# Router logits in 32-column tiles, a later global weight fold, and the last expert pairs' additions on VectorE

**Trace summary.** The page is one execution under the profiler, slowest core; times in us unless marked ns, Lnnn a source line. Parts: engine busy times, 40 slices in busy tenths (PEclk is TensorE's granted clock), DMA queues, the critical chain, the costliest instruction groups (busy, mean ns, idle before and its releaser), DMA issues.

```text
span 1562.5 us, 37414 instructions
## 1 busy us (share of the span) xinstructions
PE 1454.0 (93%) x12648; PEld 1061.9 (68%) x12648; DVE 1201.0 (77%) x3471; ACT 907.1 (58%) x1919; POOL 729.8 (47%) x1123
## 2 busy tenths in 40 slices
PE   5799999999999999999999999999999846999992
PEld 3466777777777777777777777777777535777771
DVE  2576888878888888888888888888888653888874
ACT  3256677777676776777767777667776542222220
POOL 2113444445444444445545555554444340566666
PEclk9899999999999999999999999999999977999996
DMA  6889666666566677676766766665666304455540
GB/s 132 144 222 216 110 108 105 104 108 111 109 111 109 110 122 108 109 116 109 116 107 110 114 108 115 105 106 105 105 98 103 106 15 126 139 178 171 160 133 11
DMA packets 253709, 183.39 MB, mean 117 GB/s; under 512 B 29492, under 2 KB 252151, under 8 KB 253518
## 3 DMA queue, kind: packets, MB, share of 16 engines
q1 hardware_dynamic: 232414, 164.49, 56.3%
q10 hardware_dynamic: 14192, 12.79, 3.0%
q0 software_dynamic: 6912, 3.73, 1.1%
HBM read 55.78 MB, written 38.04 MB: 60 GB/s over the span
## 4 chain that ended last, share of the span: by engine, by line
PE 81%; issue 5%; SPq 3%; ACT 3%; DMA 3%; DVE 2%; POOL 2%; ACTq 1%; POOLq 0%; DVEq 0%
PE bank L1322 14%; PE bank L1474 9%; PE bank L1311 7%; PE bank L1433 7%; PE bank L1329 6%; PE bank L1353 6%; PE bank L1286 5%; PE bank L1301 4%; PE bank L1350 3%; PE bank L1276 3%; PE bank L1280 3%; PE bank L1288 3%; PE bank L1487 2%; PE bank L1406 2%; PE bank L1499 2%
## 5 line engine op out<-in xcount | busy, mean ns | idle before, releaser
L944 DVE TENSOR_REDUCE mx<-bank 128x2 f32<-128x512 f32 (+1 forms) x768 | 512.4, 674 | 164.1 <-PE bank L1350 137.2
L702 ACT ACTIVATE pt<-bank 128x512 f32<-128x512 f32 x768 | 445.5, 593 | 195.7 <-PE bank L1288 152.6
L1322 PE MATMUL bank<-xnT,weff 128*128 128x256 f32 x1024 | 250.6, 388 | 6.7 <-DVE rest L928 6.0
L545 POOL TENSOR_TENSOR parts<-rest,parts 128x512 bf16<-128x512 f32 x128 | 148.5, 1160 | 202.2 <-ACT parts L719 202.2
L1322 PEld LDWEIGHTS bank<-xnT,weff 128*128 128x128 f32 x1024 | 187.6, 193 | 30.1 <-DVE rest L928 7.3
L1353 PE MATMUL bank<-stack 96*128 96x256 bf16 x1024 | 197.6, 274 | 8.6 <-DVE mx L944 8.6
L1286 PE MATMUL bank<-stack 100*128 100x256 bf16 x1024 | 196.3, 272 | 4.2 <-ACT pt L702 3.5
L1353 PEld LDWEIGHTS bank<-stack 96*128 96x128 bf16 x1024 | 84.0, 98 | 95.6 <-DVE mx L944 38.9
L1474 PE MATMUL bank<-eT,ew 128*128 128x320 f32 x512 | 145.4, 438 | 0.6 <-ACT eT L830 0.6
L1288 PE MATMUL bank<-tri,identb 128*128 128x256 bf16 x512 | 139.9, 273 | 0.0
L713 ACT ACTIVATE parts<-bank,bqk 128x256 bf16<-128x256 f32 x256 | 106.5, 467 | 48.3 <-PE bank L1322 45.5
(11 more groups left out here) (153 smaller groups left out, 2668.1 us busy)
## 6 DMA issues: line engine op xcount, KB each, us to landing
stack<-parts SPq DMA_DIRECT2D x768, 64.0 KB, 2.6
stack<-parts SPq DMA_DIRECT2D x378, 128.0 KB, 4.9
slots_scratch<-zeros ACTq DMA_DIRECT2D x16, 650.0 KB, 5.0
xr<-x SPq DMA_DIRECT2D x32, 256.0 KB
out<-obuf SPq DMA_DIRECT2D x32, 256.0 KB, 3.1
ew<-w_gate SPq DMA_DIRECT2D x32, 256.0 KB
ew<-w_up SPq DMA_DIRECT2D x32, 256.0 KB
ew<-w_down SPq DMA_DIRECT2D x32, 256.0 KB
```

Of the source, the lines that this page charges most:

```text
L545: pool.tensor_tensor(parts[:, j, 2, :], rest[:, j % 2, :], parts[:, j, 1, :], ALU.subtract).then_inc(lo_ready, 1)
L702: act.activation(pt[:, u % PTR, :], S2[u % 2][:, :], ACT.Exp).then_inc(p_ready, 1)
L944: dve.reduce_max(dst, src, AX.X).then_inc(s1_read, 1)
L1322: last = pe.matmul(bank[:, t * WIN:(t + 1) * WIN], weff[:, b, c, qk * D + t * P:qk * D + (t + 1) * P], xnT[:, par, c, :], start=(c == 0), ...
```

**Starting point.**

- time, median of 3 runs: 1566.36 us (1561.84 to 1566.91)
- the profiled execution's own time: 1564.21 us
- its span in the trace: 1562.5 us
- TensorE (PE) busy: 1454.0 us, 93% of the span
- VectorE (DVE) busy: 1201.0 us, 77%
- ScalarE (ACT) busy: 907.1 us, 58%
- GpSimd (POOL) busy: 729.8 us, 47%
- chain that ended last, by engine: PE 81%, issue 5%, DMA 3%, ACT 3%, DVE 2%, POOL 2%
- granted TensorE clock, mean: 0.974 of full speed

**Computes.**

```python
x = x + layernorm(attn(layernorm(x)))
x = x + layernorm(moe(layernorm(x)))

# attn: two branches, windows of 128 (local) and 256 (global), 16 heads of 16, causal
qs = x @ proj;  qkv = qs @ W_in.T + b_in         # the kernel folds proj and W_in into one matrix, weff
out = softmax(q k / 4 + mask) v @ W_out.T + b_out
fused = w[0] * local + w[1] * global;  attn = layernorm(fused) * gamma + beta

# moe: 32 experts, top 1, capacity C = 320 tokens each
logits = xt @ w_router                           # 256 -> 32
top1, gate = argmax and max of softmax(logits)
pos = rank of the token among those of its expert;  slot = top1 * C + pos if pos < C
y = (silu(buf @ w_gate) * (buf @ w_up)) @ w_down # per expert, buf = the rows in its slots
out = xt + y[slot] * gate                        # xt alone where the expert was full
```

**Modification.** Three parts, with the waits that go with them.

1. The router logits of a window were four matmuls with the tokens as 128-column weights and the router matrix moving (32 columns). They become eight with the router matrix as 32-column weights in four column tiles, and 64 token columns moving; VectorE then transposes the 32 x 32 blocks where it copied. They move from unit 7 to unit 5, and the first value products from 4 to 5, so that the logits stand right behind them and ahead of the second projection; the logits and projection `p1` thereby change PSUM banks.
2. The fold of the global branch's weights moves from ahead of the first step to behind the projections `p0` and `p1` of step 0, one half each, and the ScalarE copies that go with it are spread likewise. The spread of the first window's local keys is issued by SyncE, as for the later windows.
3. For the last three pairs of experts VectorE adds the residual, chunk by chunk, and GpSimd scatters each chunk as it is ready. The last two pairs are split into two parts (2 and 3 chunks). The output write of the last window goes behind the first loads of expert rows, and GpSimd's addition for it behind its scatter; one wait in `down_rest` moves behind the matmuls that don't need it.

```diff
-        PE_AT = {"xnT": 0, "p0": 2, "x2T": 3, "mT_g": 4, "p1": 5, "lg": 7, "op0": 7, "op1": 9, "p2": 11, "cs": 14, "mT_l": 15, "p3": 15, "v0": 17, "v1": 20, "g3": 1, "g0": 4, "g1": 12, "g2": 18}
+        PE_AT = {"xnT": 0, "p0": 2, "x2T": 3, "mT_g": 4, "p1": 5, "lg": 5, "op0": 7, "op1": 9, "p2": 11, "cs": 14, "mT_l": 15, "p3": 15, "v0": 17, "v1": 20, "g3": 1, "g0": 5, "g1": 12, "g2": 18}
...
         def parts_of(p):
 
-            return [(0, NCH)] if p < PAIRS - 1 else [(0, HALF), (HALF, NCH)]
+            return [(0, NCH)] if p < PAIRS - 2 else [(0, HALF), (HALF, NCH)]
 
         def part_count(p, k=0):
 
-            return p + k + 1
+            return p + k + 1 + (p == PAIRS - 1)
+
+        def rows_done(p, n):
+
+            return p * NCH + n + 1
 
         def alternate(w, per):
 
...
                                  ).then_inc(x_in[par], 16)
-                if f:
-                    wait_alone(sp, o_ready, nth(f, 1))
-                    sp.dma_start(out_w[bass.ds(num(f), 1)].rearrange("w p q f -> (w p) q f"), obuf[:, :, :]).then_inc(o_out, 16)
+                if f and num(s) < NW + 3:
+                    rows_out(f)
                 if a:
 
                     if c:
                         wait_alone(sp, s2_full, nth(c, UNITS, LU - 1))
                     spread_local(0, a, par)
-                    if num(a) >= 1:
-                        spread_local(1, a, par)
+                    spread_local(1, a, par)
                 if d:
...
             for p in range(RING):
                 pair_rows(p)
+            rows_out((None, NW - 1))
             for p in range(1, PAIRS):
...
                 if f and (num(s) < LATE or num(s) == NW + 3):
                     scatter(f, par)
+                if num(s) == NW + 3:
+                    residual(f, par)
                 if d:
                     token(d, par)
...
-            def rstd_pair(p):
-
-                for k, (lo, hi) in enumerate(parts_of(p)):
-                    pool.wait_ge(ve_ready, part_count(p, k))
-                    pool.tensor_tensor(rs_e[:, p % 2, lo:hi], ve_e[:, p % 2, lo:hi], mhalf[:, lo:hi], ALU.pow).then_inc(rs_ready, 1)
-
-            def add_pair(p, k, lo, hi):
+            def rstd_part(p, k):
+
+                lo, hi = parts_of(p)[k]
+                pool.wait_ge(ve_ready, part_count(p, k))
+                pool.tensor_tensor(rs_e[:, p % 2, lo:hi], ve_e[:, p % 2, lo:hi], mhalf[:, lo:hi], ALU.pow).then_inc(rs_ready, 1)
+
+            def rows_out(p, n):
 
                 r = p % RING
-                pool.wait_ge(ne_ready, part_count(p, k))
-                pool.tensor_tensor(zb[:, r, lo:hi, :], zb[:, r, lo:hi, :], erows[:, r, lo:hi, 0:D], ALU.add).then_inc(oe_ready, 1)
-                pool.wait_ge(oe_ready, part_count(p, k))
-                for n in range(lo, hi):
-                    pool.indirect_dma_start(
-                        out=out_t, out_offset=bass.IndirectOffsetOnAxis(ap=idx_e[:, r, n:n + 1], axis=0),
-                        in_=zb[:, r, n, :], in_offset=None, bounds_check=T - 1, oob_is_err=False).then_inc(oe_out[r], 16)
-
-            for p in range(PAIRS):
-                rstd_pair(p)
-                for k, (lo, hi) in enumerate(parts_of(p)):
-                    add_pair(p, k, lo, hi)
+                pool.indirect_dma_start(
+                    out=out_t, out_offset=bass.IndirectOffsetOnAxis(ap=idx_e[:, r, n:n + 1], axis=0),
+                    in_=zb[:, r, n, :], in_offset=None, bounds_check=T - 1, oob_is_err=False).then_inc(oe_out[r], 16)
+
+            def add_pair(p):
+
+                r = p % RING
+                pool.wait_ge(ne_ready, p + 1)
+                pool.tensor_tensor(zb[:, r, :, :], zb[:, r, :, :], erows[:, r, :, 0:D], ALU.add).then_inc(oe_ready, NCH)
+                pool.wait_ge(oe_ready, rows_done(p, NCH - 1))
+                for n in range(NCH):
+                    rows_out(p, n)
+
+            def late_rows(p, k):
+
+                for n in range(*parts_of(p)[k]):
+                    pool.wait_ge(oe_ready, rows_done(p, n))
+                    rows_out(p, n)
+
+            for p in range(PAIRS - 3):
+                rstd_part(p, 0)
+                add_pair(p)
+            rstd_part(PAIRS - 3, 0)
+            rstd_part(PAIRS - 2, 0)
+            late_rows(PAIRS - 3, 0)
+            rstd_part(PAIRS - 2, 1)
+            late_rows(PAIRS - 2, 0)
+            rstd_part(PAIRS - 1, 0)
+            late_rows(PAIRS - 2, 1)
+            rstd_part(PAIRS - 1, 1)
+            late_rows(PAIRS - 1, 0)
+            late_rows(PAIRS - 1, 1)
...
-            n = 0
-            for b in range(2):
-                for c in range(2):
-                    act.wait_ge(w_fold, n + 1)
-                    for lo, scale in ((0, QSCALE), (256, 1.0)):
-                        act.activation(weff[:, b, c, lo:lo + 256].rearrange("p (x d h) -> p x d h", d=HD, h=8),
-                                       banks[n][:, lo:lo + 256].rearrange("p (x h d) -> p x d h", d=HD, h=8), ACT.Copy, scale=scale)
-                    act.wait_ge(w_fold, n + 2)
-                    act.activation(weff[:, b, c, 512:768], banks[n + 1][:, 0:256], ACT.Copy).then_inc(w_fold_out, 1)
-                    n += 2
+            def folded_qk(b, c):
+
+                act.wait_ge(w_fold, 4 * b + 2 * c + 1)
+                for lo, scale in ((0, QSCALE), (256, 1.0)):
+                    last = act.activation(weff[:, b, c, lo:lo + 256].rearrange("p (x d h) -> p x d h", d=HD, h=8),
+                                          banks[2 * c][:, lo:lo + 256].rearrange("p (x h d) -> p x d h", d=HD, h=8), ACT.Copy, scale=scale)
+                last.then_inc(w_fold_out, 1)
+
+            def folded_v(b, c):
+
+                act.wait_ge(w_fold, 4 * b + 2 * c + 2)
+                act.activation(weff[:, b, c, 512:768], banks[2 * c + 1][:, 0:256], ACT.Copy).then_inc(v_fold_out, 1)
+
+            folded_qk(0, 0)
+            folded_qk(0, 1)
...
                 for k in range(UNITS):
                     if s[0] is None and s[1] == 0:
-                        if k == at["mid1"] + 4:
-                            spread_local_key(a, par)
+                        if k == 1:
+                            folded_v(0, 0)
+                            folded_v(0, 1)
+                        if k == 23:
+                            act.wait_ge(fus_sem, 1)
+                            act.activation(fus_e[:, :], fus[:, :], ACT.Exp, bias=fus_m[:, 0:1]).then_inc(fus_exp, 1)
...
                     for j in range(4):
+                        if num(s) == 0 and j in (1, 2) and k == at[f"p{j}"]:
+                            folded_qk(1, j - 1)
+                            folded_v(1, j - 1)
                         if a and k == at[f"p{j}"]:
                             projected_high(j, a)
...
                     wait(dve, gsum_ready, back(d))
                     wait(dve, slot_ready, back(d))
-                    dve.tensor_copy(lg[:, :, :], pj_bank("lg")[:, 0:2 * E].rearrange("p (q e) -> p q e", q=2)).then_inc(top_made, 1)
+                    dve.transpose(lg[:, :, :].rearrange("p q e -> p (q e)"), pj_bank("lg")[:, 0:2 * 32]).then_inc(top_made, 1)
...
+            def late_rows(p, k):
+
+                r = p % RING
+                lo, hi = parts_of(p)[k]
+                dve.wait_ge(rs_ready, part_count(p, k))
+                for n in range(lo, hi):
+                    dve.tensor_scalar(zb[:, r, n, :], zb[:, r, n, :], mv_e[:, p % 2, n, 0:1], rs_e[:, p % 2, n:n + 1],
+                                      ALU.subtract, ALU.mult).then_inc(ne_ready, 1)
+                for n in range(lo, hi):
+                    dve.wait_ge(ne_ready, PAIRS - 3 + (p - PAIRS + 3) * NCH + n + 1)
+                    dve.tensor_tensor(zb[:, r, n, :], zb[:, r, n, :], erows[:, r, n, 0:D], ALU.add).then_inc(oe_ready, 1)
 
             norms(0)
             norms(1)
             for p in range(PAIRS):
                 hidden(2 * p)
+                if p == PAIRS - 1:
+                    late_rows(p - 1, 0)
                 if p:
                     take_rest(p - 1)
-                    row_stats(p - 1, 0, 0, NCH)
+                    row_stats(p - 1, *((1, HALF, NCH) if p == PAIRS - 1 else (0, 0, NCH)))
                 hidden(2 * p + 1)
                 take_head(p)
-                if p:
-                    scale_rows(p - 1, 0, 0, NCH)
+                if p >= PAIRS - 2:
+                    row_stats(p, 0, 0, HALF)
+                    late_rows(p - 1, p + 2 - PAIRS)
+                elif p:
+                    scale_rows(p - 1)
                 if p + 2 < PAIRS:
                     norms(p + 2)
             last = PAIRS - 1
-            row_stats(last, 0, 0, HALF)
             take_rest(last)
             row_stats(last, 1, HALF, NCH)
-            scale_rows(last, 0, 0, HALF)
-            scale_rows(last, 1, HALF, NCH)
+            late_rows(last, 0)
+            late_rows(last, 1)
...
+            def fold_weights(b, c):
+
                 for kc in range(2):
```

(47 more changed lines are left out.)

**After the run.** Faster: a run takes 2.2% less time than it did.

The changed kernel takes 1529.09 us, the median of four runs (1527.1 to 1531.41), where the kernel before takes 1565.49 us, the median of four (1561.84 to 1566.91). The ratio is 0.9781, with a 95% interval of 0.9762 to 0.9799: about 34 us, and 36 us between the medians. The forecast was 1544 us, and 1533 us at the least. The profiled execution after took 1530.39 us, with a span of 1528.6 us, 33.9 us less than the span before.

The account below looks back on a forecast made before the run. TensorE was taken to bound the attention steps (93% busy, 81% of the chain), other chains the start and end. Steps 9, end 9 and start 4 sum to 22 us saved, so 1544 us, range 1533 to 1556.

Parts of the forecast that it names:

- the logits: Attention steps: logits in 32-column tiles save about 0.4 us on each of 32 steps, 12 us, of which 9 kept.
- the start: Before the first steps: half of the 12.29 us fold goes behind the first projections; row maxima start 4 us earlier.
- the end: Last expert pairs: VectorE's additions by chunk let GpSimd's last scatter start near 1545 instead of 1554.65, saving about 9 us.
- The price of the tiles: Attention steps: sixteen 64-column records take at most 0.5 us, estimated from the value products, against 0.87 us for the logits.
- The deduction: Attention steps: 12 us cut to 9, as VectorE gets its next scores later and TensorE will wait for it.
- The feared case: Attention steps: crowded unit starves VectorE, TensorE loses 1 us a step, 32 us, about 1576 us; chance of slower 0.02.

**Why the forecast was wrong.**

The forecast was a gain of 22 us, from three terms: 9 us for the logits, 4 for the start, 9 for the end. About 34 us came. The term for the end was right, the one for the logits was far too small, and the one for the start somewhat too small.

**The main cause: the logits.** With the logits alone put back (form and unit), the kernel took 1551.87 us instead of 1529.09, and each step was 37.27 us, as before the change, instead of 36.74. By ratios to the kernel before, taken on the same chip, that is 20 us, uncertain by some 6, of a gain of 34. The forecast had 9. Its mechanism, fewer microseconds of TensorE in every step, was right; the term was mis-sized, in two steps. The steps alone show it: 0.53 us in each, or 14.1 us in the 26 steps from 5 to 30 of the profile, where the forecast had 0.4 us a step and then took 3 us off. (With the start and the end, below, the parts add up to 40 us where 34 came, within their uncertainties.)

- *The price of the tiles.* The forecast took the value products' 0.03 us a record (32 records of 128 columns in 1.01 us) for records of half the columns, "at most 0.5 us", and so 0.4 us a step. A bound was used as an estimate. In the trace the logits take 0.33 us behind the products instead of 0.87, and the products 0.90 us instead of 1.01. The neighbours' terms were not counted at all: scores ahead of column-tiled work hold TensorE for 0.32 us instead of 0.22, and products and logits together pay that entry once. The Trainium skill, page "TensorEngine Tiling (Array Packing)", section Key Properties, says that changing the tiling mode drains TensorE; the trace agrees in that a change costs time, 0.10 us to enter and 0.11 us when other work follows the products. With the tiles left in their old unit, apart from the value products, the step was 36.88 us: 0.39 us of the gain are the form's and 0.14 the place's. With the old form in the new unit it was 37.42 us, longer than before: the logits then profit from no shared entry and take 0.92 us, and the 48-column transposes, which had stood behind the products, pay 0.10 us for their own.
- *The deduction.* The forecast took 3 us off because value products, logits and a projection in one unit would leave VectorE without scores and TensorE waiting for it later. That hardly happened. The list of TensorE's waits in the changed kernel, between 200 and 1200 us (us in total, times, longest), is this:

```profile
PE bank L1328 <- issue: 1.7, 4, 1.0
PE bank L1407 <- DVE mx L977: 1.1, 4, 0.4
PE bank L1440 <- ACT xn L766: 1.0, 1, 1.0
```

The wait for VectorE's maxima (`mx`) is 1.1 us in some 27 steps. What the logits free on TensorE (0.55 us a step by its timeline) counts almost in full (0.53), and the step is the same to 0.01 us for long stretches: this step, bound by TensorE, gave back what was taken from TensorE. The feared case, 1 us more a step and 1576 us, was not near.

**The start: right in kind, too small.** The forecast said that the first projection would start some 5 us earlier, the second 3 to 4, and kept 4 us. They start 3.8 us (19.93 to 16.15) and 3.0 us (23.77 to 20.73) earlier: the half fold ahead of them starts 2.5 us later than the whole one did, as it now waits for both halves of a weight matrix, which the forecast did not have. But the first keys' rows were issued by ScalarE behind its copy of the third projection and are now issued by SyncE; by the chain that adds 3.3 us, less 0.7 for a longer transfer, so that the row maxima begin 5.6 us earlier. The forecast passed over that part of the change, and no run had it alone. With the start put back alone the maxima began at 41.18 us instead of 34.52 and the kernel took 1537.07 us: by ratio 6 us, uncertain by some 5. The first steps differ by up to 7 us between executions with the same start, so the rest of the 7.6 us that the profile shows by step 5 can't be shared out.

**The end: right.** The forecast had the last scatter start some 14 us after TensorE's end instead of 23.6, and 9 us saved. In the trace it is 14.83 us from the last pair's first gating, against 23.61, and the span's end is 8.9 us nearer. With GpSimd's additions put back it was 23.61 us again; the timed runs put this part at 14 us, uncertain by some 5. TensorE did not slip through VectorE's added work: from the first load of expert rows to the last gating it is 235.19 us, against 235.66.

**What the forecast did not have: the passage to the experts.** From the last window's logits to the first load of expert rows it is 8.77 us instead of 11.06. There TensorE has little to do (busy for some 2 of the 16 us ahead of the logits), and its granted clock is 0.50 of full speed while the logits run (1.2 GHz, the lower of its two levels), before and after: they went from 1.90 to 0.69 us. The rest is the order of GpSimd's last residual addition and VectorE's routing. With the logits put back and the addition still behind the last scatter, the passage took 9.97 us; with the short logits and the addition put back ahead of the scatter, 9.06. So the order gains 1.1 us beside the long logits, and 0.3 beside the short ones. All this is 2.3 us of the 34, and the part of it that hangs on the logits is in their 20.

**What to carry to other kernels.**

Where one engine has no idle time in a loop, price a change by its start-to-start times there, with its neighbours', and multiply by the count; take off something for waits only if the trace shows that wait. Here a product with 32 output columns was cheaper with the narrow matrix as weights in column tiles (0.45 us with its entry, instead of 0.87), and more so next to other column-tiled work (0.33 us); moving tiled work away from a tiled neighbour cost that neighbour its own entry. For a start or an end, follow the chain through every issue, since who issues a transfer, and behind what, moved the start as much as the matmuls did.

**What the runs showed of the hardware.**

Entering 32- or 48-column tiles from 128-column work cost TensorE 0.09 to 0.10 us in every case read here (the scores ahead held it 0.31 or 0.32 us instead of 0.22), while 32-column work directly behind other 32-column work paid no such entry, and the work ahead of it held TensorE 0.11 us less (0.90 us instead of 1.01).

A GpSimd addition over 512 float32 columns held up small VectorE instructions that started in it: a negation of 128 x 2 values took 1.27 us instead of 0.17, ending 0.02 us after the addition (the median of the kernel's 32 such negations is 0.16), and in another run a product of 128 x 64 took 0.47 us instead of 0.21, ending 0.08 us after it. A reciprocal inside that second addition took its 0.17 us. The Trainium skill, page "Trainium Architecture — The Big Picture", section What this means for kernel authors, says that VectorE and GpSimd share a pair of SBUF ports under an exclusive lock. The two held instructions agree with that; why the reciprocal passed was not tried.
